# Gated attention kernel: the last weight's low parts taken off GpSimd and built by accumulating transfers, with smaller moves around it

## The chip, the cores and the metric

One Trainium2 chip, one program on its 8 cores. Each core has five engines that run their own instruction lists and wait for one another by semaphores: TensorE (PE, matrix products into PSUM; its weight loads are PEld in the profile), VectorE (DVE), ScalarE (ACT), GpSimd (POOL) and SyncE (SP, which here only issues transfers). The metric is device time in microseconds of the slowest core: 91.43 us before, the median of 3 runs (90.89 to 91.51).

## The reference, cut to what matters

```python
q = (x @ WQ_w + WQ_b).reshape(Bx, Lx, nh, d)      # x: 4 x 1024 x 512, 16 heads of 64
k = (x @ WK_w + WK_b).reshape(Bx, Lx, nh, d)
ak = (ax @ WK_w + WK_b).reshape(Bx, 1, nh, d)     # ax: one condition row per batch
av = (ax @ WV_w + WV_b).reshape(Bx, 1, nh, d)
pad_k = jnp.pad(k, ((0, 0), (1, 1), (0, 0), (0, 0)))
k_shift = jnp.stack([pad_k[:, t:Lx + t] for t in range(3)], axis=3)
K = concat([akb, k_shift]); V = concat([avb, k_shift])   # 4 keys per token: condition, left, own, right
alphas = softmax(einsum('blhd,blhjd->blhj', q, K) / 8)
att = einsum('blhj,blhjd->blhd', alphas, V)
out = x + att @ WO_w + WO_b
```

Every token attends to four things only: the condition row and the tokens left, own and right. The values are the keys of the same tokens, except for the condition, which has its own value av.

## The kernel before, in words

A core has half of one batch, 512 tokens, worked in two halves h = 0, 1 of 256 tokens. The 1024 channels lie in 8 tiles c of 128. Products are made nearly exact in three passes: every operand is split into a high part (rounded to fp32r) and a low part (the rest), and high x high, low x high and high x low are summed (`three_passes`, L306; 4 matmuls a pass). The high part of a weight tile is one ScalarE copy (`weight_high`, L460), its low part one GpSimd or VectorE subtraction, raw minus high (`weight_low`, L720 and L558).

Order of the work on TensorE: keys and queries of half 0, tile by tile; keys and queries of half 1, with the score collections and the spreading of the softmax weights of half 0 between them (`collect_scores`, `spread_weights`); then the output product. For the output, `output_of(h, c, t)` issues three matmuls for channel tile c and 128 tokens t: attention high x wo high, attention high x wo low, attention low x wo high. It waits for the wo tile's low part only at h = 0, t = 0.

VectorE multiplies query by three shifted keys (`score_terms`, L570), sums half 0's terms of the first `SUMMED` = 6 tiles itself (`sum_scores`), does the softmax (`logits_shifted`, `softmax_weights`), makes the weighted values (`value_terms`, L594) and the low part of the attention (`value_low`, L610). GpSimd adds the three taps (`pair_taps`, `add_value`). ScalarE brings keys out of PSUM (`keys_out`, L472) and makes the high part of the attention (`value_high`, L498). The value of the condition is a row product with wv: four tiles on VectorE (`cond_value_of`), four as a GpSimd product and a ScalarE sum (`cond_product`, L731; `cond_sum`, L489). VectorE then forms `cond_value_biased` and `key_to_value` from it (`cond_differences`, L623), which the first `value_terms` reads.

Weights, wv, wo and x (for the residual) pass through a ring of 8 raw slots, in the order of `ITEMS`: SP issues a load when the slot's earlier tile has been used (`load`, L265). wo tile c takes slot c behind wv tile c; the residual's tile t takes slot t behind wo tile t. The output bias is added to the residual by one accumulating transfer that GpSimd issues (`add_bias`, L750): 128 partitions x 4 x 512, 1 MB.

No planner sets the order: each engine's list is written out by hand, and the ends of the three functions `_` of vector, gpsimd and scalar are these lists.

## Time and profile before

| | us |
|---|---|
| median of 3 runs | 91.43 |
| profiled execution, its own time | 91.94 |
| its span, first to last instruction, core 0 | 90.1 |
| spans of the eight cores | 88.3 to 90.1 |
| busy on core 0: PE, DVE, POOL, ACT | 83.1, 64.8, 59.6, 38.1 |

The granted TensorE clock is full speed in all 40 slices. A busy time is a sum over the whole span; what bounds a stage is read from the waits at its end. In a timeline row the columns are start, duration, engine, line, operation, out<-in, and in brackets the idle time before it with what ended that; rows of one kind in a stretch are merged (x2). A row of ScalarE, VectorE or GpSimd can overlap the next one by up to a tenth of a microsecond, so that spacing, not duration, adds up.

### The profile page before, as it was taken

How to read it: one execution, taken by the hardware profiler on the slowest of the kernel's cores; microseconds unless marked ns; L12 is line 12 of the kernel's file. 1: busy time of each engine (PE TensorE's matmuls, PEld its weight loads, DVE VectorE, ACT ScalarE, POOL GpSimd, SP SyncE). 2: the span in 40 equal slices, each digit the busy share in tenths (PEclk: the TensorE clock that was granted, in tenths of full speed). 3: DMA queues.
4: the chain of work that ended last, by engine and by line, in shares of the span. 5: the costliest groups of instructions: out<-in, count | busy, mean ns of one | idle time of the engine just before them, and what ended most of it. 6: DMA issues, size and time to landing. Idle time of an engine off the chain costs nothing.

```text
span 90.1 us, 1595 instructions; the slowest of 8 cores (88.3 to 90.1 us)
## 1 busy us (share of the span) xinstructions
PE 83.1 (92%) x598; PEld 72.1 (80%) x598; DVE 64.8 (72%) x94; ACT 38.1 (42%) x91; POOL 59.6 (66%) x61
## 2 busy tenths in 40 slices
PE   5997889999999999999997999997999999997960
PEld 4774789999999997999993999985788856785730
DVE  1064244678656993299989999998593999999760
ACT  6326298744877313779662233134300042334000
POOL 0140099999999909939699999999441379993000
PEclk9999999999999999999999999999999999999999
DMA  2959998999999997977763000000000997000173
GB/s 16 316 112 292 304 280 213 192 193 312 176 251 332 337 217 254 307 148 217 153 200 89 27 0 0 0 7 0 4 0 0 117 208 140 0 0 0 59 279 135
DMA packets 7592, 13.25 MB, mean 147 GB/s; under 512 B 1056, under 2 KB 1312, under 8 KB 7584
## 3 DMA queue, kind: packets, MB, share of 16 engines
q1 hardware_dynamic: 7056, 12.10, 49.9%
q0 software_dynamic: 528, 1.05, 7.0%
q8 instruction: 5, 0.08, 0.4%
q14 instruction: 3, 0.02, 0.1%
HBM read 12.10 MB, written 1.05 MB: 146 GB/s over the span
## 4 chain that ended last, share of the span: by engine, by line
PE 45%; POOL 19%; DVE 16%; DMA 8%; issue 4%; SPq 2%; ACT 1%; DVEq 1%; POOLq 0%
PE ps_q L313 16%; PE ps_k L313 15%; DMA raw<-in_wk 8%; POOL wo_lo L723 7%; DVE value_terms_apart L600 6%; POOL pair_value L740 5%; POOL value L747 5%; DVE wk_lo L612 5%; DVE value L607 2%; DVE x_raw L600 2%; PE ps_o L375 2%; PE ps_k L402 2%; PE ps_o L398 2%; PE ps_o L402 2%; PE ps_o L399 2%
## 5 line engine op out<-in xcount | busy, mean ns | idle before, releaser
L723 POOL TENSOR_TENSOR wk_lo<-raw,wk_hi 128x512 fp32r<-128x512 f32 x8 | 10.4, 1300 | 9.6 <-ACT wk_hi L463 9.6
L600 DVE SCALAR_TENSOR_TENSOR value_terms_apart<-keys,key_to_value,ps_s 128x768 f32<-128x768 f32 x12 | 12.0, 1005 | 1.3 <-PE ps_s L388 1.3
L740 POOL TENSOR_TENSOR pair_value<-value_terms_apart 128x256 f32<-128x256 f32 x11 | 9.2, 835 | 4.6 <-DVE value_terms_apart L600 4.6
L313 PE MATMUL ps_q<-x_hi,wq_hi 128*128 128x256 f32 x64 | 10.8, 288 | 0.6 <-ACT wq_hi L463 0.6
L723 POOL TENSOR_TENSOR wo_lo<-raw,wo_hi 128x512 fp32r<-128x512 f32 x8 | 10.3, 1295 | 1.4 <-ACT wo_hi L463 1.4
L313 PE MATMUL ps_k<-x_hi,wk_hi 128*128 128x258 f32 (+1 forms) x64 | 10.7, 287 | 0.3 <-ACT wk_hi L463 0.3
L487 ACT ACTIVATE keys<-ps_k,neg_cond_key 128x257 f32<-128x257 f32 (+1 forms) x16 | 7.6, 473 | 7.7 <-PE ps_k L313 7.7
L313 PE MATMUL ps_k<-x_hi,wk_lo 128*128 128x258 f32 (+1 forms) x64 | 10.6, 285 | 0.1
L313 PE MATMUL ps_k<-x_lo,wk_hi 128*128 128x258 f32 (+1 forms) x64 | 10.7, 284 | 0.0
L313 PE MATMUL ps_q<-x_hi,wq_lo 128*128 128x256 f32 x64 | 10.5, 283 | 0.0
L313 PE MATMUL ps_q<-x_lo,wq_hi 128*128 128x256 f32 x64 | 10.4, 282 | 0.0
L313 PEld LDWEIGHTS ps_q<-x_hi,wq_hi 128*128 128x128 f32 x64 | 8.8, 189 | 2.0 <-ACT wq_hi L463 1.1
L582 DVE SCALAR_TENSOR_TENSOR score_terms_apart<-ps_q,biases,keys 128x768 f32<-128x768 f32 x8 | 8.1, 1013 | 3.1 <-PE ps_q L313 3.1
L502 ACT ACTIVATE wk_hi<-value,cond_value_biased 128x256 fp32r<-128x256 f32 x8 | 4.1, 511 | 13.8 <-DVE value L607 7.0
L313 PEld LDWEIGHTS ps_k<-x_hi,wk_hi 128*128 128x128 f32 x64 | 9.2, 193 | 0.8 <-ACT wk_hi L463 0.5
L723 POOL TENSOR_TENSOR wq_lo<-raw,wq_hi 128x512 fp32r<-128x512 f32 x7 | 9.2, 1307 | 0.0
L313 PEld LDWEIGHTS ps_k<-x_hi,wk_lo 128*128 128x128 f32 x64 | 8.9, 190 | 0.4 <-POOL wk_lo L723 0.4
L747 POOL TENSOR_TENSOR value<-pair_value,value_terms_apart 128x256 f32<-128x256 f32 x11 | 8.2, 745 | 1.4
L313 PEld LDWEIGHTS ps_k<-x_lo,wk_hi 128*128 128x128 f32 x64 | 8.9, 189 | 0.2
L313 PEld LDWEIGHTS ps_q<-x_hi,wq_lo 128*128 128x128 f32 x64 | 8.8, 189 | 0.2 <-DVE wq_lo L561 0.2
L313 PEld LDWEIGHTS ps_q<-x_lo,wq_hi 128*128 128x128 f32 x64 | 8.8, 188 | 0.0
L612 DVE SCALAR_TENSOR_TENSOR att_lo<-value,cond_value_biased,att_hi 128x256 fp32r<-128x256 f32 x8 | 6.3, 787 | 1.9 <-ACT att_hi L502 1.8
(85 smaller groups left out, 165.9 us busy)
## 6 DMA issues: line engine op xcount, KB each, us to landing
raw<-in_wk SPq DMA_DIRECT2D x8, 256.0 KB, 6.7
raw<-in_wq SPq DMA_DIRECT2D x8, 256.0 KB, 6.7
raw<-in_wv SPq DMA_DIRECT2D x8, 256.0 KB, 7.9
raw<-in_wo SPq DMA_DIRECT2D x8, 256.0 KB, 4.6
x_raw<-in_xT SPq DMA_DIRECT2D x4, 258.0 KB, 6.2
raw<-in_x SPq DMA_DIRECT2D x4, 256.0 KB, 3.2
raw<-in_bo POOLq DMA_DIRECT2D x1, 1024.0 KB, 10.3
out<-raw SPq DMA_DIRECT2D x3, 256.0 KB, 2.2
```

The costliest lines, as they stand in the source:

```text
L313: mm = pe.matmul(dst, stat[a](k), mov[b](k), start=(a, b, k) == (0, 0, 0), stop=(a, b, k) == (1, 0, KC - 1))
L375: mm = pe.matmul(logits[h][g * STRIP:(g + 1) * STRIP, 0:taps], collect[:, 0:STRIP], src[:, 0:taps, group(g)], start=first, stop=c == NC - 1)
L398: pe.matmul(dst, hi, w_hi["o"][:, c, :], start=c == 0, stop=False)
L402: mm = pe.matmul(dst, lo, w_hi["o"][:, c, :], start=False, stop=c == NC - 1)
L487: act.activation(dst, src, ACT.Identity, bias=neg_cond_key[:, c:c + 1]).then_inc(k_ready, 1)
L502: act.activation(att_hi[h][:, c, :], value[:, SEQ[h, c] % VALS, :], ACT.Identity, bias=cond_value_biased[:, c:c + 1]).then_inc(att_hi_read ...
L582: dve.scalar_tensor_tensor(dst, each_tap(ps_q[n % 2][:, 0:HALF]), bq[:, c:c + 1], window(c, h), ALU.add, ALU.mult).then_inc(score_term_rea ...
L600: dve.scalar_tensor_tensor(value_term[n % V_SLOTS], window(c, h), key_to_value[:, c:c + 1], alpha, ALU.add, ALU.mult).then_inc(value_term_ ...
L612: dve.scalar_tensor_tensor(att_lo[h][:, c, :], value[:, SEQ[h, c] % VALS, :], cond_value_biased[:, c:c + 1], att_hi[h][:, c, :].bitcast(F3 ...
L723: pool.tensor_tensor(w_lo[w][:, c, :], raw_slot(item), w_hi[w][:, c, :].bitcast(F32), ALU.subtract).then_inc(w_low_pool, 1)
L740: pool.tensor_tensor(pair_value[:, n % PAIRS, :], own[:, 0, :], own[:, 1, :], ALU.add).then_inc(pair_ready, 1)
L747: pool.tensor_tensor(value[:, seq % VALS, :], pair_value[:, n % PAIRS, :], value_term[seq % V_SLOTS][:, 2, :], ALU.add).then_inc(pool_valu ...
```

## The change

- wo's low parts. GpSimd's eight subtractions are gone. ScalarE, right after each wo high part, writes minus the high part into `w_lo["o"]` (`minus_high`), and GpSimd issues two transfers of four wo tiles each that add wo itself onto it (`wo_lows`): minus high plus raw. They are issued after `add_value(0, 1)` and `add_value(0, 3)`. TensorE waits for one of two semaphores `wo_low`. The residual's loads wait for `wo_minus_high`.
- ScalarE takes wo tiles two per step only for c < 2, then one, behind `value_high`; its exponential and half 1's first keys now stand ahead of all four `cond_sum`.
- The small condition differences go from VectorE to GpSimd (four 128x8 operations).
- The low part of wk's first tile goes from GpSimd to VectorE. `SUMMED` is 7: one more `sum_scores` on VectorE, one collection fewer on TensorE. On VectorE two `cond_value_of`, `score_terms(1, 3)` and `score_terms(1, 7)` stand elsewhere.
- Transfers: SP waits for x's first piece before it issues the biases and everything behind them. x's rows are padded from 258 to 264 columns and each piece lies contiguous in memory. The 256 KB table `spread` and the table `collect` become one table of 84 KB, loaded behind q tile 3; ScalarE makes the four 128x128 pieces of `spread` from it.

```diff
-DVE_LOW = [("q", 0)]
-POOL_LOW = [i for i in SPLIT if i not in DVE_LOW]
+DVE_LOW = [("k", 0), ("q", 0)]
+POOL_LOW = [i for i in SPLIT if i not in DVE_LOW and i[0] != "o"]
+WO_TILES = NC // 2
-SUMMED = 6
+SUMMED = 7
 # SP
+                    if before[0] == "o":
+                        sp.wait_ge(wo_minus_high, before[1] + 1)
-                sp.dma_start(x_raw[:, h, k, :], xT[h, :, k, :]).then_inc(x_in[h][n], 16)
+                sp.dma_start(x_raw[:, h, k, :], xT[h, n]).then_inc(x_in[h][n], 16)
...
             load_x(0, 1)
+            sp.wait_ge(x_in[0][0], 16)
             sp.dma_start(biases[:], biases_in).then_inc(small_in, 16)
...
-                if item == ("q", 1):
-                    sp.dma_start(collect[:], collect_in).then_inc(collect_in_sb, 16)
+                if item == ("q", 3):
+                    sp.dma_start(tables[:], tables_in).then_inc(tables_in_sb, 16)
-                if item == ("v", 1):
-                    sp.dma_start(spread_raw, spread_in).then_inc(spread_in_sb, 16)
 # ScalarE
+            def minus_high(c):
+                act.activation(w_lo["o"][:, c, :], raw_slot(("o", c)), ACT.Copy, scale=-1.0).then_inc(wo_minus_high, 1)
...
-            act.activation(spread[:], spread_raw, ACT.Copy).then_inc(spread_ready, 1)
-            for c in POOL_COND[:2]:
-                cond_sum(c)
+            for g in range(GROUPS):
+                act.activation(spread[:, g, :], strip_spread, ACT.Copy, scale=in_strip[:, g:g + 1]).then_inc(spread_ready, 1)
             exp_of(0)
             for c in range(NC):
                 keys_out(1, c)
                 if c == 0:
-                    for cc in POOL_COND[2:]:
+                    for cc in POOL_COND:
                         cond_sum(cc)
-                for item in islice(ahead, 2):
-                    weight_high(item)
                 if c >= 3:
                     value_high(0, c - 3)
+                for item in islice(ahead, 2 if c < 2 else 1):
+                    weight_high(item)
+                    minus_high(item[1])
 # VectorE
+                    dve.wait_ge(key_to_value_ready, 1)      # ahead of value_terms(h, 0)
-                for cc in {5: (0,), 6: (1, 2, 3)}.get(c, ()):
-                    cond_value_of(cc)
+                if c in (5, 6):
+                    cond_value_of(c - 5)
+            cond_value_of(2)
             logits_shifted(0)
+            cond_value_of(3)
             softmax_weights(0)
             score_terms(1, 0)
-            cond_differences()
             score_terms(1, 1)
             value_terms(0, 0)
             score_terms(1, 2)
             value_terms(0, 1)
+            score_terms(1, 3)
             value_low(0, 0)
-            score_terms(1, 3)
...
             value_terms(0, 7)
+            score_terms(1, 7)
             value_low(0, 5)
-            score_terms(1, 7)
 # GpSimd
+            def wo_lows(n):
+                tiles = slice(n * WO_TILES, (n + 1) * WO_TILES)
+                pool.wait_ge(wo_minus_high, tiles.stop)
+                pool.dma_start(w_lo["o"][:, tiles, :], wts["o"][tiles].rearrange("c p n -> p c n"),
+                               accum_op=ALU.add).then_inc(wo_low[n], 16)
...
-            for c in range(3):
-                weight_low(next(lows))
+            cond_keys_less_bias()
+            cond_differences()
             for h, c in POOL_SUMS:
                 pair_taps(h, c)
                 add_value(h, c)
-                for item in lows:
-                    weight_low(item)
-                    break
+                if (h, c) in ((0, 1), (0, 3)):
+                    wo_lows((1, 3).index(c))
```

GpSimd's list from the products with the condition on (`raw<-raw,cond`). Before:

```order
L734 TENSOR_TENSOR raw<-raw,cond 128x512 [waits cond_in,raw_in7]
L723 TENSOR_TENSOR wo_lo<-raw,wo_hi 128x512 [waits w_hi_ready] x3
L740 TENSOR_TENSOR pair_value<-value_terms_apart 128x256 [waits value_term_ready]
L747 TENSOR_TENSOR value<-pair_value,value_terms_apart 128x256 [waits pair_ready]
L723 TENSOR_TENSOR wo_lo<-raw,wo_hi 128x512 [waits w_hi_ready]
L740 TENSOR_TENSOR pair_value<-value_terms_apart 128x256 [waits value_term_ready]
```

The same place in the change:

```order
L743 TENSOR_TENSOR raw<-raw,cond 128x512 [waits cond_in,raw_in7]
L749 TENSOR_TENSOR cond_key<-biases,neg_cond_key 128x8 [waits neg_cond_ready,small_in]
L751 TENSOR_TENSOR cond_key<-cond_key,biases 128x8 [waits pool_step]
L757 TENSOR_TENSOR key_to_value<-cond_key,cond_value 128x8 [waits pool_step,cond_summed,wv_used]
L758 TENSOR_TENSOR cond_value_biased<-cond_value,biases 128x8
L770 TENSOR_TENSOR pair_value<-value_terms_apart 128x256 [waits value_term_ready]
L777 TENSOR_TENSOR value<-pair_value,value_terms_apart 128x256 [waits pair_ready]
L770 TENSOR_TENSOR pair_value<-value_terms_apart 128x256 [waits value_term_ready]
L777 TENSOR_TENSOR value<-pair_value,value_terms_apart 128x256 [waits pair_ready]
L763 DMA wo_lo<-in_wo 128x4x512 [waits wo_minus_high]
L770 TENSOR_TENSOR pair_value<-value_terms_apart 128x256 [waits value_term_ready]
```

The three subtractions ahead of the first pair and the one behind each sum are gone; four small operations stand ahead, and a transfer stands behind the second sum (another behind the fourth).

ScalarE's list from the exponential of half 0 (`expd`) to half 1's third keys (`keys`). Before:

```order
L491 ACTIVATE raw,cond_value<-raw 128x512 [waits cond_product_ready] x2
L496 ACTIVATE expd<-expd 128x256 [waits shifted_ready]
L487 ACTIVATE keys<-ps_k,neg_cond_key 128x256 [waits k_done]
L491 ACTIVATE raw,cond_value<-raw 128x512 [waits cond_product_ready] x2
L463 ACTIVATE wo_hi<-raw 128x512 [waits raw_in0]
L463 ACTIVATE wo_hi<-raw 128x512 [waits raw_in1]
L487 ACTIVATE keys<-ps_k,neg_cond_key 128x256 [waits k_done]
L463 ACTIVATE wo_hi<-raw 128x512 [waits raw_in2]
L463 ACTIVATE wo_hi<-raw 128x512 [waits raw_in3]
L487 ACTIVATE keys<-ps_k,neg_cond_key 128x256 [waits k_done]
```

The same place in the change:

```order
L513 ACTIVATE expd<-expd 128x256 [waits shifted_ready]
L504 ACTIVATE keys<-ps_k,neg_cond_key 128x256 [waits k_done]
L508 ACTIVATE raw,cond_value<-raw 128x512 [waits cond_product_ready] x4
L477 ACTIVATE wo_hi<-raw 128x512 [waits raw_in0]
L480 ACTIVATE wo_lo<-raw 128x512
L477 ACTIVATE wo_hi<-raw 128x512 [waits raw_in1]
L480 ACTIVATE wo_lo<-raw 128x512
L504 ACTIVATE keys<-ps_k,neg_cond_key 128x256 [waits k_done]
L477 ACTIVATE wo_hi<-raw 128x512 [waits raw_in2]
L480 ACTIVATE wo_lo<-raw 128x512
```

The exponential no longer stands behind two sums, and between two keys there are now four copies where there were two.

## Rows read from the trace of the kernel before

**Rows 1.** The page's first part: span, then busy time, share, instructions of TensorE.

```profile
span 90.1 us, 1595 instructions; the slowest of 8 cores (88.3 to 90.1 us)
PE 83.1 (92%) x598; PEld 72.1 (80%) x598; DVE 64.8 (72%) x94; ACT 38.1 (42%) x91; POOL 59.6 (66%) x61
```

**Rows 2.** The chain of waits in order of time: start, length, what.

```profile
3.07 7.58 DMA raw<-in_wk
...
33.54 1.22 PE ps_o L375 x24
...
43.91 1.02 DVE value_terms_apart L600
...
61.89 1.02 DVE x_raw L582
...
68.26 0.23 PE ps_q L402
68.49 0.39 PE ps_s L386 x4
```

**Rows 3.** Timeline of ScalarE, 4 to 41 us.

```profile
4.27 0.73 ACT L470 ACTIVATE x_hi<-x_raw 128x258 fp32r<-128x258 f32 x2
...
35.30 0.63 ACT L491 ACTIVATE raw<-raw 128x512 f32<-128x512 f32 x1 [3.37 <-POOL raw L734]
...
37.17 0.40 ACT L496 ACTIVATE expd<-expd 128x256 f32<-128x256 f32 x1
...
39.67 1.14 ACT L463 ACTIVATE wo_hi<-raw 128x512 fp32r<-128x512 f32 x2
40.72 0.45 ACT L487 ACTIVATE keys<-ps_k,neg_cond_key 128x256 f32<-128x256 f32 x1
```

**Rows 4.** The page's transfers: queue, count, KB each, us from issue to landing.

```profile
raw<-in_x SPq DMA_DIRECT2D x4, 256.0 KB, 3.2
raw<-in_bo POOLq DMA_DIRECT2D x1, 1024.0 KB, 10.3
```

**Rows 5.** Windows: stretch, length, busy time of each engine, clock, DMA share, GB/s.

```profile
4.50:5.50 1.00, 1.00 (x4) 0.71 (x4) 0.78 (x1) 0.50 (x2) 1.00 (x1) 1.00 0.22 27
22.50:25.00 2.50, 2.50 (x23) 2.50 (x22) 1.62 (x3) 1.85 (x5) 2.50 (x3) 1.00 0.96 181
26.00:29.00 3.00, 3.00 (x28) 3.00 (x27) 1.98 (x2) 2.35 (x6) 3.00 (x4) 1.00 0.98 313
```

**Rows 6.** Timeline of GpSimd, 33 to 68 us.

```profile
33.98 5.03 POOL L734 TENSOR_TENSOR raw<-raw,cond 128x512 f32<-128x512 f32 x4 [2.68 <-DMA raw<-in_wv]
...
46.51 1.29 POOL L723 TENSOR_TENSOR wo_lo<-raw,wo_hi 128x512 fp32r<-128x512 f32 x1
47.76 0.91 POOL L740 TENSOR_TENSOR pair_value<-value_terms_apart 128x256 f32<-128x256 f32 x1
48.74 0.73 POOL L747 TENSOR_TENSOR value<-pair_value,value_terms_apart 128x256 f32<-128x256 f32 x1
...
63.40 0.83 POOL L747 TENSOR_TENSOR value<-pair_value,x_raw 128x256 f32<-128x256 f32 x1
66.49 1.42 POOL L755 DMA_DIRECT2D raw<-in_bo  x1 [2.27 <-issue]
```

**Rows 7.** Timeline of VectorE, 40 to 43 us.

```profile
41.59 0.15 DVE L628 TENSOR_TENSOR cond_key<-biases,neg_cond_key 128x8 f32<-128x8 f32 x1
41.78 1.16 DVE L631 TENSOR_TENSOR key_to_value<-cond_key,cond_value_biased 128x8 f32<-128x8 f32 x1
```

**Rows 8.** Windows of the 2.27 us ahead of GpSimd's transfer.

```profile
64.75:65.15 0.40, 0.40 (x4) 0.31 (x3) 0.00 (x0) 0.40 (x2) 0.00 (x0) 1.00 0.05 20
65.15:66.49 1.34, 1.34 (x7) 1.12 (x6) 1.13 (x3) 0.14 (x1) 0.00 (x0) 1.00 0.00 0
```

**Rows 9.** Line 755 alone: the transfer's time to landing on cores 2, 3, 1.

```profile
DMA to landing us min/median/max: 8.7/8.7/8.7
...
DMA to landing us min/median/max: 9.0/9.0/9.0
...
DMA to landing us min/median/max: 9.4/9.4/9.4
```

More of the change, by code:

```diff
@@ L186, in build @@
         w_low_pool = sem("w_low_pool")
+        wo_minus_high = sem("wo_minus_high")
+        wo_low = [sem(f"wo_low{n}") for n in range(NC // WO_TILES)]
         x_hi_ready = sem("x_hi_ready")
@@ L666, in _ @@
             x_low(1)
-            weight_low(next(lows))
+            for _ in DVE_LOW:
+                weight_low(next(lows))
             x_low(2)
@@ L758, in _ @@
             lows = iter(POOL_LOW)
-            for _ in range(len(POOL_LOW) - NC):
-                weight_low(next(lows))
+            for item in lows:
+                weight_low(item)
             second_x_low()
@@ L816 @@
         own = {
-            "xT": np.stack([part.T.reshape(KC, P, XCOLS).transpose(1, 0, 2) for part in halves]),
+            "xT": np.stack([np.pad(part.T.reshape(2, KC // 2, P, XCOLS).transpose(0, 2, 1, 3), [(0, 0)] * 3 + [(0, XPAD - XCOLS)])
+                            for part in halves]),
             "x": row[:TOK].reshape(TILES, P, C),
@@ L827 @@
     wide = {"k": ap["wk"], "q": ap["wq"], "o": ap["wo"], "v": ap["wv"], "x": ap["x"]}
-    build(nc, ap["xT"], wide, ap["cond"], ap["bo"], ap["biases"], ap["collect"], ap["spread"], out)
+    build(nc, ap["xT"], wide, ap["cond"], ap["bo"], ap["biases"], ap["tables"], out)
     got = run(nc, in_maps, core_ids=list(range(CORES)))
```

61 lines of the change are left out of this document (34 added, 27 removed).

## The prediction

> **What bounds the kernel now.** I read the top of the page first: span 90.1 us on the slowest core, TensorE 92% busy, GpSimd 66% [rows 1]. Such a share says little here, because TensorE's matmuls overlap and each stage has its own limit. The chain of waits tells the stages [rows 2]. It starts with a load: the second wk tile is issued at 3.07 and takes 7.58 us. Then TensorE is on the chain without a break until about 43 us. At 43.91 the chain changes hands: VectorE's first `value_terms`, then, turn by turn, GpSimd's sums and its wo subtractions, up to `score_terms(1, 7)` at 61.89. Behind that come the last score collection, the softmax of half 1, and TensorE's spreading at 68.49, which is ready together with the last output matmul ahead of it (68.26). From there to the end, 90.07 - 68.49 = 21.6 us, the order of work is the same in both kernels. So the time changes by what the start and the arrival at the spreading of half 1 change by.
>
> **The start.** Before, SP issues wk tile 1 at 3.07. Now it waits for x's first piece, which was in by 4.27 [rows 3], so that, with one issue of 0.47 for the biases between, wk tile 1 goes out at about 4.75. It landed at 10.65; a load on quiet queues needs 3.2 us [rows 4], so the later issue need not be the last to end: 4.75 + 3.2 is 7.95. Whether the transfers ahead of it gain from the hold cannot be seen. From 4.5 to 5.5 us hardly any data moves (27 GB/s [rows 5]); closing that gap wholly would be 1.0 us, and 1.7 us is the loss if wk tile 1 simply moves with its issue. I take nothing for either. x's rows move at 181 GB/s in the stretch that is mostly x, weights at 313 [rows 5]. A piece of 258 KB takes 1.4 us by the one and 0.8 by the other; padding and contiguity may give all of the 0.6 or none. I take a third, 0.2 us off. The low part of wk tile 0 on VectorE costs nothing: GpSimd did nothing else before wk tile 1 came, and VectorE waits for wq then.
>
> **The collection** dropped on TensorE is a third of 1.22 us [rows 2], 0.4 us. The added `sum_scores` lies in VectorE's wait for the next query tile.
>
> **Up to the first value_terms.** GpSimd's condition products wait 2.68 us for wv and run 33.98 to 39.01 [rows 6]. The 256 KB of `spread` that were ahead of wv are gone: at 313 GB/s 0.8 us. The last product ends at 38.2, its ScalarE sum 0.66 later (39.67 - 39.01 before), at 38.9. The exponential, once behind two sums (35.30 to 37.17), is not later than before. ScalarE then makes four copies where it made two; two took 39.67 to 40.72 [rows 3], so 0.525 each and 2.1 for four. The second keys of half 1 start at 41.0 (before 40.72) and are out at 41.5, `score_terms(1, 1)` follows, and `value_terms(0, 0)` one spacing of 0.93 behind it: 42.4 against 43.91. The three small operations that stood on VectorE took 2.2 us there, 40.78 to 42.94, because two of them waited for GpSimd's subtractions: 1.16 us for one, 0.15 for the one that met none [rows 7]. On GpSimd four of them lie between 38.9 and 42.4; even at 0.9 us each they only just fill that gap. The third keys come after four more copies: 41.0 + 0.35 + 2.1 + 0.45 = 43.9, so `value_terms(0, 1)` starts at 44.8, where it stood two spacings behind 43.91, at 45.8. The gain shrinks from 1.5 to 1.0 us: ScalarE is late next.
>
> **GpSimd in the value stage.** Eight subtractions of 1.29 us go, 10.3 us; five of them stood between the sums. What comes is two transfers. The only one of this kind in the trace, of the same shape and size, shows 1.42 us, with 2.27 us ahead of it in which GpSimd had nothing to wait for [rows 6]. I count both as GpSimd's, 3.7 us. In the gap 8 KB move (20 GB/s over 0.40 us, then 0 [rows 8]) though no load of the kernel is under way; I read it as instructions fetched at the first use, and spare the second transfer the 0.93 us up to 65.15. The Trainium skill's Perfetto Trace Analysis, in its section on SWDGE, says that such a transfer has no start marker and ends in the profile when the last core has written its descriptors. That agrees with the row, and would make the whole gap GpSimd's.
>
> A pair and a sum take 1.7 us, 47.76 to 49.47 [rows 6]. Then:
> - (0, 1) is summed at 45.8 + 1.7 = 47.5. First transfer: 47.5 + 2.27 + 1.42 = 51.2.
> - (0, 2) and (0, 3): 3.3 us more, 54.5. The second transfer also needs the eighth minus-high copy. That stands behind `value_high(0, 2)`: 52.9 + 0.45 + 1.05 = 54.4. Both arrive together.
> - Second transfer: gap 1.34, issue 55.9, GpSimd free at 57.3.
> - (0, 4) at 59.0, its high and low parts 1.0, `value_terms(0, 7)` 0.93: `score_terms(1, 7)` at 60.9 against 61.89. GpSimd would give the spreading 1.0 us back.
>
> **When the low parts land.** The bias transfer took 10.3 us from issue to landing on core 0 [rows 4], 8.7, 9.0 and 9.4 on three others [rows 9]; I take 9.2. The first wo transfer lands at 49.8 + 9.2 = 59.0, before TensorE, which can be at the first output product no sooner than 59.5 (2.4 us before 61.89: the 1.0 of waiting and the 0.4 of the collection off 60.9). The second lands at 55.9 + 9.2 = 65.1. From tile 4 on TensorE waits for it. Then come 4 + 1 output groups, 15 matmuls of 0.23 us, 3.45 us, and the spreading at 68.55 instead of 68.49. This is the later of the two paths, so the gain of GpSimd is not seen.
>
> A sentence apart for a page: DMA: Bandwidth & Descriptors in the Trainium skill, section on the anatomy of a SWDGE transfer, fits 2.0 us + bytes / 436e3 per transfer, 4.4 us for 1 MB; by it the sum would stop at GpSimd's path (last rival below). The bias transfer's 8.7 to 10.3 speak against it.
>
> **Sum.** Start -0.2, spreading +0.1, rest 0: 0.1 us less. The profiled execution took 91.94, 0.5 above the median; set against the median, 91.43 - 0.1 = **91.3**. With the collection, the copies and the landing each off by half a microsecond its own range is 90.4 to 92.2.
>
> **The rivals.**
> - *The transfers are dearer, slower than before.* Both pay the whole gap and the second takes core 0's 10.3: 54.5 + 2.27 + 10.3 = 67.1, the spreading at 70.5, 2.0 us late: 93.3 with the start. For it: the gap is seen on one transfer only, and here loads of all cores and the first wo transfer share the queues. It decides from a landing at 66.0 on. If GpSimd were held until the data move it would be worse still.
> - *The gap is not GpSimd's.* Each transfer holds it 1.42 us. Then (0, 3) is summed at 52.3, the second transfer lands near 61.7, and `score_terms(1, 7)` follows its query tile at 59.5, 2.4 us earlier: 89.0 with the start. Against it: nothing else can fill 2.27 us on an engine with its waits met.
> - *The hold opens the start.* The idle 1.0 us of the loads closes: 90.3. For it: wk tile 1 takes 7.58 us where 3.2 is possible. Against: what is held was queued behind what should gain.
> - *The low parts land early.* SP moves 1 MB at 313 GB/s in 3.4 us; with 3.2 less 0.8 of fixed time that is 5.8 us, the landing 61.7, and GpSimd's path is the bound, 1.0 us less: 90.3. Page and rows differ most here.
>
> **How the numbers follow.** Forecast 0.38, dearer transfers 0.27, gap not GpSimd's 0.15, open start 0.12, early landing 0.08. A measurement of this kernel tells about 1% (0.9 us) from no change. Faster by more: the last three, nearly whole, 0.33. Slower by more: the second and the forecast's upper end, 0.33. Within: 0.34. The range goes from the cheap transfer to somewhat past the dear one, 89.1 to 93.9.
>
> **What would show it.** GpSimd's wo transfers with about 2.3 and 1.3 us idle ahead of them; `value_terms(0, 0)` near 42.4; `score_terms(1, 7)` near 60.9; a TensorE wait of 1 to 3 us at the low product of output tile 4, released by the transfer at about 65; VectorE's small operations gone. Wrong is the forecast if wk tile 1 lands more than 0.7 us off 10.65, if no such wait is there, or if the second transfer lands after 66.

## The result: the slowest core later, most cores earlier

The changed kernel took 92.59 us (median of four, 91.87 to 93.62) against 91.34: ratio 1.0116, interval 1.0059 to 1.0173, 1.2% slower. The forecast was 0.1 us faster. A ratio here is the kernel's time over that of the kernel before, run beside it, with its 95% interval in brackets. This one rests on three executions. Run again unaltered the changed kernel gave 1.0008 (0.9972 to 1.0044, as g1) and 1.0028 (0.9994 to 1.0063, as k4), from ten and nine executions; weighted by their number the three make 1.003. So the first 1.2% was mostly an unlucky draw, and what is left is within 1%. The interesting part is under that small number: the mean over all cores fell by 0.55 us, and the slowest core did not keep it. It was lost again in four places: the order ahead of the last softmax costs every core the same, and three losses show on some cores only.

A ratio compares the executions within 1.5% of their kernel's fastest in which no die ran at a lower clock; means, slowest cores and counts of low cores leave out only executions in which two or more cores of a die ran at a mean clock near 0.84.

The page of the slowest core, top and clock; columns as in [rows 1]:

```profile
span 90.5 us, 1586 instructions; the slowest of 8 cores (87.4 to 90.5 us)
PE 83.4 (92%) x590; PEld 72.9 (81%) x590; DVE 62.6 (69%) x93; ACT 42.2 (47%) x102; POOL 51.2 (57%) x58
PEclk9997599999999999999999999999999999999998
wo_lo<-in_wo POOLq DMA_DIRECT2D x2, 1024.0 KB, 9.8
raw<-in_bo POOLq DMA_DIRECT2D x1, 1024.0 KB, 10.2
```

ScalarE's share rose from 42% to 47% and GpSimd's fell from 66% to 57%; the others changed little. Now the cores, span and mean granted clock:

```profile
core 0: 90.5 us, clock 0.977
core 1: 88.0 us, clock 1.000
core 4: 87.6 us, clock 1.000
core 7: 89.3 us, clock 0.981
```

Six of eight are at 87.4 to 88.5, where all eight were at 88.3 to 90.1 before. Two ran at a lower mean clock. The chain of waits of core 0 (start, duration, what), beside [rows 2]:

```profile
1.17 4.75 DMA x_raw<-in_xT
5.95 0.43 ACT x_hi L487
6.40 0.77 DVE x_lo L584 x2
7.17 0.61 DVE wk_lo L578
7.82 0.80 PE ps_k L327 x2
...
59.43 1.24 PE ps_q L327 x9
60.67 0.48 issue
61.15 1.02 DVE x_raw L599
62.16 1.30 DVE att_lo L630 x2
63.46 0.34 DVE peak L643
...
64.70 0.41 ACT att_hi L519
65.11 0.10 issue
65.20 0.47 PE ps_o L412
```

Between 7.82 and 60.67 every row of the chain is TensorE. The turn-taking of VectorE and GpSimd that ran from 43.91 to 61.89 is gone. Stage by stage, means over the eight cores of the profiled execution, in brackets lowest and highest:

| stage, us | before | changed |
|---|---|---|
| to the third `neg_cond_key` (third key product done) | 15.95 (15.4 to 16.5) | 15.77 (14.8 to 17.3) |
| from there to `score_terms(1, 7)` | 44.78 (44.4 to 45.5) | 43.81 (43.80 to 43.81) |
| to half 1's maximum | 1.71 | 2.24 |
| to the spreading of half 1 | 4.72 (4.67 to 4.77) | 4.69 (4.60 to 5.35) |
| from there to the end of the last `value_low` | 15.44 | 15.51 |

The second line is the gain: 43.81 on all eight cores, TensorE without a wait. The third holds a loss of 0.53 us that every core has: `score_terms(1, 7)` now stands ahead of `value_low(0, 5)`, and two low parts lie between it and the maximum of half 1. The first and the fourth line hide losses of single cores in their upper ends.

**Loss 1, the start.** On core 0 x's first piece was copied at 5.95 instead of 4.27. TensorE then stood idle for 1.33 us (`ps_k L327 <- ACT x_hi L487`), and the third key product came 0.96 late. Windows of core 0 (columns as in [rows 5]):

```profile
6.00:8.00 2.00, 1.27 (x5) 0.89 (x6) 1.60 (x4) 1.60 (x5) 0.00 (x0) 0.96 0.29 93
8.00:10.00 2.00, 2.00 (x8) 1.81 (x9) 1.13 (x4) 0.34 (x2) 0.00 (x0) 0.50 1.07 193
10.00:12.00 2.00, 2.00 (x12) 1.86 (x12) 0.00 (x0) 1.16 (x2) 0.47 (x1) 0.68 0.83 284
```

After a stretch in which TensorE was busy 1.27 us of 2, its clock is at 0.50 (1.2 GHz) until about 11.2; 8 matmuls fit in two microseconds. The DMA engines are at 0.29 from 6 to 8 us. Core 7 shows the same. A late x alone does not do it: core 2 of the same execution copied x's first piece at 5.67, TensorE idled 0.79 us there, and its clock stayed at full speed.

**Loss 2, the second transfer of wo.** GpSimd's timeline on core 0:

```profile
47.55 0.73 POOL L777 TENSOR_TENSOR value<-pair_value,value_terms_apart 128x256 f32<-128x256 f32 x1
48.22 1.42 POOL L763 DMA_DIRECT2D wo_lo<-in_wo  x1
49.58 0.90 POOL L770 TENSOR_TENSOR pair_value<-value_terms_apart 128x256 f32<-128x256 f32 x1
...
54.87 1.30 POOL L763 DMA_DIRECT2D wo_lo<-in_wo  x1 [2.08 <-ACT wo_lo L480]
55.69 1.24 POOL L770 TENSOR_TENSOR pair_value<-value_terms_apart 128x256 f32<-128x256 f32 x1
...
62.06 0.73 POOL L777 TENSOR_TENSOR value<-pair_value,x_raw 128x256 f32<-128x256 f32 x1
62.72 1.29 POOL L785 DMA_DIRECT2D raw<-in_bo  x1
```

No gap stands ahead of any of the three transfers; the only idle time is 2.08 us for ScalarE's eighth minus-high copy. The second one lands late enough to stop TensorE at output tile 4:

```profile
64.10 0.40 PE L416 MATMUL ps_o<-wo_hi,att_lo 128*128 128x512 f32 x1
65.20 0.47 PE L412 MATMUL ps_o<-wo_hi,att_hi 128*128 128x512 f32 x1 [0.71 <-ACT att_hi L519]
```

The row names ScalarE, but by count of the groups this is tile 4, whose attention high part was ready at 59.2. So it waits for the transfer, and the copy that ended at 65.09 came last by chance. Where no copy was near, the profile names the transfer (e1 below).

**Loss 3, the end.** An instruction fetch by DMA has moved from 82 to 84 us to the last microseconds of the span or behind it, on some cores. It is told with m1 below.

### The profile page after: what moved, and what is told of

Read it like the earlier page. It is cut to its first block, busy times and chain, and to the rows that moved or that the text cites. A ratio compares the mean times of both kernels' runs of the same rounds, so it can differ in the third digit from the quotient of the medians.

```text
span 90.5 us, 1586 instructions; the slowest of 8 cores (87.4 to 90.5 us)
## 1 busy us (share of the span) xinstructions
PE 83.4 (92%) x590; PEld 72.9 (81%) x590; DVE 62.6 (69%) x93; ACT 42.2 (47%) x102; POOL 51.2 (57%) x58
## 4 chain that ended last, share of the span: by engine, by line
PE 68%; DVE 18%; DMA 5%; issue 3%; ACT 1%; DVEq 1%; SPq 0%
PE ps_q L327 26%; PE ps_k L327 26%; DMA x_raw<-in_xT 5%; DVE wk_lo L630 5%; DVE value_terms_apart L618 5%; PE ps_o L389 4%; DVE value L625 2%; DVE x_raw L618 2%; PE ps_k L416 2%; PE ps_o L333 2%; DVE att_lo L630 1%; PE ps_o L412 1%; PE ps_k L413 1%; PE ps_k L412 1%; DVE x_raw L599 1%
## 5 line engine op out<-in xcount | busy, mean ns | idle before, releaser
L770 POOL TENSOR_TENSOR pair_value<-value_terms_apart 128x256 f32<-128x256 f32 x11 | 9.7, 886 | 13.0 <-DVE value_terms_apart L618 13.0
L732 POOL TENSOR_TENSOR wk_lo<-raw,wk_hi 128x512 fp32r<-128x512 f32 x7 | 9.0, 1292 | 11.7 <-ACT wk_hi L477 11.7
L327 PE MATMUL ps_k<-x_hi,wk_hi 128*128 128x258 f32 (+1 forms) x64 | 10.7, 286 | 1.3 <-ACT x_hi L487 1.3
L327 PE MATMUL ps_q<-x_hi,wq_hi 128*128 128x256 f32 x64 | 11.0, 291 | 0.0
L327 PE MATMUL ps_k<-x_hi,wk_lo 128*128 128x258 f32 (+1 forms) x64 | 10.8, 288 | 0.2 <-DVE wk_lo L578 0.2
L327 PE MATMUL ps_k<-x_lo,wk_hi 128*128 128x258 f32 (+1 forms) x64 | 10.7, 285 | 0.0
L327 PEld LDWEIGHTS ps_k<-x_hi,wk_hi 128*128 128x128 f32 x64 | 9.1, 191 | 1.9 <-issue 1.7
L327 PE MATMUL ps_q<-x_hi,wq_lo 128*128 128x256 f32 x64 | 10.6, 286 | 0.0
L327 PE MATMUL ps_q<-x_lo,wq_hi 128*128 128x256 f32 x64 | 10.6, 285 | 0.0
L327 PEld LDWEIGHTS ps_q<-x_hi,wq_hi 128*128 128x128 f32 x64 | 9.1, 193 | 1.1 <-issue 0.9
L327 PEld LDWEIGHTS ps_k<-x_hi,wk_lo 128*128 128x128 f32 x64 | 9.0, 194 | 0.4 <-DVE wk_lo L578 0.4
L327 PEld LDWEIGHTS ps_k<-x_lo,wk_hi 128*128 128x128 f32 x64 | 9.0, 190 | 0.2 <-DVE x_lo L584 0.2
L327 PEld LDWEIGHTS ps_q<-x_lo,wq_hi 128*128 128x128 f32 x64 | 9.1, 194 | 0.0
L327 PEld LDWEIGHTS ps_q<-x_hi,wq_lo 128*128 128x128 f32 x64 | 9.1, 194 | 0.0
L416 PE MATMUL ps_k<-wo_hi,wk_lo 128*128 128x512 f32 x16 | 6.7, 417 | 0.5 <-DVE wk_lo L630 0.4
L333 PE MATMUL ps_o<-att_lo 128*128 128x512 f32 x14 | 6.1, 591 | 1.1 <-DVE value L668 1.1
## 6 DMA issues: line engine op xcount, KB each, us to landing
raw<-in_bo POOLq DMA_DIRECT2D x1, 1024.0 KB, 10.2
```

The lines of the kernel that those rows point to most:

```text
L327: mm = pe.matmul(dst, stat[a](k), mov[b](k), start=(a, b, k) == (0, 0, 0), stop=(a, b, k) == (1, 0, KC - 1))
L333: pe.matmul(ps_o[0][:], warm, warm.unsqueeze(1).to_broadcast([P, C // P, P]), start=True, stop=True)
L416: mm = pe.matmul(dst, lo, w_hi["o"][:, c, :], start=False, stop=c == NC - 1)
L732: pool.tensor_tensor(w_lo[w][:, c, :], raw_slot(item), w_hi[w][:, c, :].bitcast(F32), ALU.subtract).then_inc(w_low_pool, 1)
L770: pool.tensor_tensor(pair_value[:, n % PAIRS, :], own[:, 0, :], own[:, 1, :], ALU.add).then_inc(pair_ready, 1)
```

## The experiments

"Mean" is the mean over cores and executions of the span, "slowest" that of each execution's slowest core. The executions of the kernel before that ran beside gave a mean of 88.7 to 89.0 and a slowest of 89.4 to 89.8.

**e1, e2, e3, e4: one part of the change undone each.**

```diff
-            sp.wait_ge(x_in[0][0], 16)                        # e1
-XPAD = 264                                                    # e2, and xT as before
+XPAD = XCOLS
-DVE_LOW = [("k", 0), ("q", 0)]                                # e3
+DVE_LOW = [("q", 0)]
-                if (h, c) in ((0, 1), (0, 3)):                # e4, and three lows ahead, no minus_high
-                    wo_lows((1, 3).index(c))
+                for item in lows:
+                    weight_low(item)
+                    break
```

> The changed kernel without the wait for x's first part on SP's queue; all else as in the change. Theory H (the hold): in the changed kernel the two cores whose first part of x was copied after 5.4 us had TensorE idle around 5.2 to 7.8 us and a granted clock of 0.50 from about 7.8 to 11.1 us, because the hold lets every late landing of x delay key tile 1 as well; without it key tile 1 is issued at 3.07 again, the clock stays above 0.99 on all cores, and the slowest core gains the 1.0 us that its second key product lost: 91.3 us less about 1, so 90.2 to 90.8. Theory P (the padded, contiguous x itself lands late, hold or no hold): x is still copied after 5.4 us on some core and the clock still falls there; 91.8 to 92.8. Theory K (the low part of key tile 0 moved to VectorE leaves the idle time): as under P, the clock still falls on one or two cores. Theory W (the two transfers of wo on GpSimd disturb the later stages): no change against the changed kernel, 92.3.

Measured: 1.0052 (1.0019 to 1.0086), mean 88.45, slowest 90.0.

> The changed kernel with x laid out and transferred as before (258 columns, part of a longer row), the hold kept. Theory P: the first part of x is copied at 4.3 to 5.05 us on all cores, as in the kernel before, no core's clock falls, 90.2 to 90.8. Theories H, K: some cores still copy it after 5.4 us and lose the clock; 91.8 to 93. Theory W: 92.3, with the gain of the middle missing as now.

Measured: 0.9952 (0.9912 to 0.9992), mean 88.16, slowest 89.4.

> The changed kernel with the low part of key tile 0 back on GpSimd, the hold kept. Theory K: TensorE's low product of key tile 0 starts with its other two (about 0.4 us earlier on a late core, 7.4 instead of 7.82), the idle time before it goes, and the clock stays up on all cores: 90.5 to 91.3. Theory H: the idle time ahead of x (1.33 us on the slowest core) and the late key tile 1 remain, and a core or two still loses the clock: 91.8 to 92.8. Theory P: as H.

Measured: 0.9954 (0.9909 to 0.9998), mean 88.22, slowest 89.3.

> The changed kernel with wo's low parts computed by GpSimd again (three ahead of the value sums, one behind each), no transfer of wo by GpSimd and no copy of minus the high part; everything else as in the change. What the transfers are worth by themselves: from the third key product to the last score terms the changed kernel takes 43.81 us on every core, TensorE dense, against 44.8 to 45.5 before. Theory T (that gain comes from the transfers): the stretch goes back to 44.5 or more and the slowest core is 0.7 to 1.5 us longer than the changed kernel's, other things equal: 93. Theory D (it comes from the dropped collection, 0.4, and from the small differences and the new order on VectorE): the stretch stays at 43.8 to 44.0 and the time is that of the changed kernel, 92.3. Theory W (the transfers cost): 91.3 or less.

Measured: 0.9978 (0.9939 to 1.0016), mean 88.33, slowest 89.5. The middle stage took 43.55 to 43.81 on all cores with GpSimd's subtractions back. Theory T falls and D stands: the 1.0 us of the middle does not come from the transfers. What is left is the dropped collection, the small differences on GpSimd and the order on VectorE; no run parts these three. On core 3 of e4 the stretch starts and ends with these rows, 43.80 apart:

```profile
15.44 0.17 ACT L489 ACTIVATE neg_cond_key<-ps_k 128x1 f32<-128x1 f32 x1 [0.99 <-PE ps_k L322]
59.24 1.02 DVE L593 SCALAR_TENSOR_TENSOR x_raw<-ps_q,biases,keys 128x768 f32<-128x768 f32 x1 [0.48 <-issue]
```

Of H, P and K none came out as written: e2 and e3 gained alike and e1 did not, and in each of the four, two or three of 80 cores had a mean clock below 0.99. In e4's trace core 6 had x copied at 4.19; TensorE idled 1.48 us at 7.1 and its clock was 0.50 from 9.5 to 12.9. So a late x is not the only way to lose the clock. e1's trace settled loss 2: core 0, where the transfer issued at 53.57 was the longer of two landings (9.7 and 10.9 us):

```profile
62.80 0.40 PE L415 MATMUL ps_o<-wo_hi,att_lo 128*128 128x512 f32 x1
64.61 0.47 PE L411 MATMUL ps_o<-wo_hi,att_hi 128*128 128x512 f32 x1 [1.42 <-DMA wo_lo<-in_wo]
DMA to landing us min/median/max: 9.7/10.3/10.9
```

Over all traces the wo transfers landed 8.3 to 11.7 us behind their issue. TensorE wants tile 4 9.5 us behind the issue when nothing holds it (core 1 of the change: 53.03 and 62.49). One core of eight waits in the first trace of the change, four, six and seven in those of e1, e2 and e3, up to 1.65 us (e2, core 3).

**g1, g2: the change again, and the second transfer earlier.** g2 differs by one number:

```diff
-                for item in islice(ahead, 2 if c < 2 else 1):
+                for item in islice(ahead, 2 if c < 3 else 1):
```

> The changed kernel once more, unaltered, beside the other three, so that all are measured on one chip. Its three executions so far gave 91.87 to 92.92. If that was a fair sample: ratio to before 1.007 to 1.015, the mean of the slowest core's span about 90.0 (before 89.55), the mean over all cores 88.4 (before 88.8), and two or three of a hundred cores below a mean clock of 0.99. If the sample was unlucky, as its like in three variants (0.995, 0.995, 1.005) suggests: ratio 0.995 to 1.005.

Measured: 1.0008 (0.9972 to 1.0044), mean 88.23, slowest 89.6; 4 of 96 cores low.

> The changed kernel with one number altered: ScalarE makes two high parts and two minus-high copies behind key product 2 of the second half as well, so that copy 8 ends about 50.5 instead of 54.57 and the second transfer of wo can issue behind the value sum of (0,3), near 52.8 instead of 54.87 (core 0's clock). Theory L (the second transfer lands 9.4 to 11.3 us after its issue, and where that is over 9.4 TensorE waits at output tile 4): no core waits there any more; from the last score terms to the spreading of half 1 every core takes 6.8 us, where the changed kernel's slowest took 7.58 and others up to 8.5; the mean over cores falls by 0.2 to 0.4 and the slowest core by 0.4 to 0.9, ratio 0.990 to 0.998. Theory S (the slowest core is set by the start alone): within 0.2 of the changed kernel. The rival against L: an earlier issue delays GpSimd's sums of (0,4), and those of ScalarE, and the landing takes as much longer: no difference.

Measured: 0.9897 (0.9861 to 0.9932), mean 87.95, slowest 88.9. In its trace (core 0) the transfer needs no copy any more and TensorE does not stop at tile 4:

```profile
50.57 1.29 POOL L763 DMA_DIRECT2D wo_lo<-in_wo  x1
61.92 0.39 PE L416 MATMUL ps_o<-wo_hi,att_lo 128*128 128x512 f32 x1
62.15 0.39 PE L412 MATMUL ps_o<-wo_hi,att_hi 128*128 128x512 f32 x1
```

From the maximum to the spreading it is 4.60 to 4.71 on all cores (the change: 4.60 to 5.35 in its first trace, e1 up to 6.05, e2 up to 6.22). Theory L holds: beside the change run again (g1) the ratio is 1.1% lower, the mean 0.28 us and the slowest core 0.7 us (medians of all executions 90.66 and 91.45). So the late landing costs about 0.3 us in the mean and 0.7 on the slowest core; it is not the whole loss. The rival against L was half right: over the traces of all kernels with the early issue, the second transfer is issued 2.1 us sooner and lands 0.9 us sooner (9.5 to 11.7 us behind its issue, mean 10.6, against 8.4 to 11.1, mean 9.4). That is enough: TensorE waits over 0.1 us at tile 4 on 4 of 56 cores instead of 31 of 64.

**g3, g4, j1: both start edits undone, alone and with two more.** g4 and j1 are the same kernel; it has g2's number and

```diff
-            value_low(0, 6)
             logits_shifted(1)
+            value_low(0, 6)
             value_low(0, 7)
```

> The changed kernel with both undone, x laid out as before and the low part of key tile 0 on GpSimd; the hold and the rest kept. Each by itself gave 0.995. If the two act on different things (where x lands, and how soon TensorE gets the low part), together they give more: ratio 0.988 to 0.993. If each was only the scatter of the start and of the landing of wo's second half: 0.993 to 0.998, and as the changed kernel measured again beside it.

Measured: 0.9963 (0.9924 to 1.0002), mean 88.17, the same as e2, e3 and g1: what e2 and e3 gained by themselves had been scatter, and what padding and low part of key tile 0 do is too small for these times. In the traces the middle stage is 43.80 to 43.81 with padded x (e1, e3, k3) and 43.72 to 43.73 without (g3, g4, j1), 0.08 us.

> As the run before, with the earlier second transfer, and VectorE's low part of (0,6) moved from ahead of the second half's score maximum into its wait for the exponential. Theory L and the chain of the softmax: the maximum starts 0.4 us earlier on every core, so the spreading of half 1 does where no transfer holds it, and no core waits at output tile 4; from the last score terms to that spreading 6.4 to 6.5 us instead of 6.8; mean over the cores 87.4 to 87.7, slowest 88.3 to 88.8, ratio 0.983 to 0.990. If the low part of (0,6) becomes what TensorE waits for at output tile 6: 6.8 as now.

Measured: 0.9822 (0.9768 to 0.9876) from three executions; and on another chip, as j1:

> The best variant so far (x laid out as before, low part of key tile 0 on GpSimd, earlier second transfer, low part of (0,6) behind the maximum) once more, beside the three that alter it. Its first measurement: ratio 0.982, mean over cores 87.2 in three executions. Expected 0.980 to 0.988, mean over cores 87.2 to 87.5.

Measured: 0.9931 (0.9886 to 0.9975), mean 88.05 (before 88.99 there). 0.982 was again a small sample. The medians of the executions that the means count, 91.44 against 91.54, differ by less than the ratio does, and the slowest core gained 0.2 us (89.6 against 89.8). VectorE's rows (g4, core 0) show the moved low part behind the exponent's input, and the maximum waiting for TensorE alone; from `score_terms(1, 7)` to the maximum 1.81 instead of 2.24:

```profile
59.56 0.48 DVE L630 SCALAR_TENSOR_TENSOR att_lo<-value,cond_value_biased,att_hi 128x256 fp32r<-128x256 f32 x1
60.43 0.42 DVE L643 TENSOR_REDUCE peak<-ps_o 128x64 f32<-128x256 f32 x1 [0.40 <-PE ps_o L389]
60.89 0.42 DVE L645 SCALAR_TENSOR_TENSOR expd<-peak,ps_o 128x256 f32<-128x256 f32 x1
61.23 0.48 DVE L630 SCALAR_TENSOR_TENSOR att_lo<-value,cond_value_biased,att_hi 128x256 fp32r<-128x256 f32 x1
```

The spreading then comes 4.76 behind the maximum instead of 4.60, so 0.27 of the 0.43 arrives.

**j2, j3, j4: that kernel without the hold; with `WARM = 12`; with GpSimd's wo low parts.**

> That variant without the wait for x's first part on SP's queue. Theory H2 (the hold brings part of the start's gain, since key tile 1 and what follows no longer share the DMA engines with x): the third key product is done 0.2 to 0.4 us later in the mean over cores, ratio 0.984 to 0.992. Theory N (the hold does nothing in the mean; the start's gain of about 0.5 us comes from the constants' transfer behind query tile 3 instead of query tile 1): within 0.002 of the run beside it. Theory H (the hold costs, through the clock): no core below a mean clock of 0.99, and 0.976 to 0.982.

Measured: 0.9945 (0.9905 to 0.9984), mean 88.30 (j1 88.05), slowest 89.1 (j1 89.6), low cores 1 of 96 (j1 5 of 96). Here the hold makes the mean better and the slowest worse.

> That variant with 12 instead of 10 warm-up matmuls on TensorE ahead of the first key product. Theory C (a core whose clock falls is one where TensorE stood idle between the last warm-up, near 5.2, and x's first part, and then between its parts; the lost 1 to 2 us make it the slowest of eight in a good part of the executions): no core of the 96 is below a mean clock of 0.99 (3 or 4 of 96 in the changed kernel), the executions at 91 to 93 vanish, and the slowest core's mean span falls by 0.1 to 0.4, at a cost of 0.2 to 0.4 us on those cores where x is early. Rival: the clock falls on what TensorE does from 6 to 10 us, which waits for query tile 0 and x's second part; two more matmuls ahead change nothing in that, 1 to 4 of 96 cores are low again and the mean rises by 0.2.

Measured: 0.9921 (0.988 to 0.9962) from five executions, but the median of all 12 was 92.26, where j1 had 91.44; 4 of 88 cores low. Theory C falls: in its trace the lowest clock was on core 2, where the warm-up ran to 6.55 without a gap and TensorE idled 1.7 us at 10.6, before key tile 1.

> That variant with wo's low parts computed by GpSimd as in the kernel before, no transfer of wo by GpSimd, no copy of minus the high part. Theory O (the two transfers bring at best 0.3 us in the spans, and cost 0.2 us outside them, where the time beyond the slowest span was 1.81 with GpSimd's low parts and 2.0 with the transfers, up to 3.3 in one execution): time beyond the span 1.80 to 1.85 in all executions, ratio within 0.003 of the variant with transfers, and less scatter. Theory T2 (once they are issued early, the transfers are worth what the change wanted): ratio 0.004 to 0.010 higher than the variant's.

Measured: 0.9924 (0.9883 to 0.9964), the same as j1; 7 of 96 cores were low. Once well placed, transfers and subtractions are worth the same. But the time beyond the span went up to 2.68 here too, without any transfer of wo: theory O's cause was wrong.

**k1 to k4: the hold alone in the kernel before, the constants moved there, the early transfer without the hold, the change a third time.** Edits: k1 adds the hold's line to the kernel before; k2 makes `("q", 1)` there `("q", 3)`; k3 is g2 without the hold.

> The kernel before with one line added, SP's wait for x's first part ahead of the biases. Over all executions so far, without those in which a whole die was slow, a core's mean clock was under 0.99 in 3 of 744 cases in the kernel before, in 3 of 176 in variants of the change without the hold, and in 37 of 888 with it. Theory H3 (the hold lowers the mean, since the first tiles share the DMA engines with less, and makes single cores lose the clock, since on a core with a late x everything behind it is late too): the mean over cores is 88.4 to 88.6 (before 88.8 to 89.0), 2 to 6 of 96 cores are below 0.99 and these are 1.5 to 2.5 us longer; ratio 0.998 to 1.004. Rival (the low clocks come from the rest of the change, the kept hold being chance): at most 1 of 96, ratio 0.995 to 0.998. Second rival (the hold does nothing): as the kernel before in both.

Measured: 0.9963 (0.9935 to 0.9991), mean 88.23 against 88.69, 1 of 80 cores low. The hold gains 0.46 us in the mean, half of it kept by the slowest (89.17 against 89.41). Theory H3 expected 2 to 6 of 96 low cores; one of 80 is the rival's count.

> The kernel before with the constants of the collection transferred behind query tile 3 instead of query tile 1, nothing else. Theory N (the start's gain of about 0.5 us in the mean over cores, third key product at 15.3 to 15.8 instead of 15.95, comes from this transfer having left the queue ahead of key tile 2): mean over cores 88.3 to 88.5 and ratio 0.993 to 0.997. Rival (it is the x layout or chance): ratio 0.998 to 1.002.

Measured: 1.0033 (1.0001 to 1.0065), mean 88.91. Theory N falls.

> The changed kernel without the hold and with the earlier second transfer of wo, x padded and the low part of key tile 0 on VectorE as in the change. With the hold this was 0.990. Theory H3: fewer low clocks, 0 to 2 of 96, a mean over cores 0.2 to 0.4 higher than with the hold (88.1 to 88.3), ratio 0.992 to 0.997, and from the last score terms to the spreading of half 1 never over 7.0 us. Rival (no hold is simply better): 0.984 to 0.989.

Measured: 0.9944 (0.9911 to 0.9977), mean 88.10, 1 of 96 low; maximum to spreading 4.60 to 4.61.

> The changed kernel unaltered a third time, for its ratio: 1.012 from three executions, then 1.001 from ten. If the first was an unlucky draw: 0.997 to 1.005, mean over cores 88.1 to 88.3, 3 to 7 of 96 cores below 0.99. If chips differ: 1.008 or more.

Measured: 1.0028 (0.9994 to 1.0063), mean 88.23, 3 of 88 low.

**m1, m2: TensorE's program ten matmuls longer.** In the change the profiled core 4 ended at 87.6; behind that its DMA queues show one more packet, a fetch of 16 KB of instructions (first row below), and m1's core 4 shows its own at about 79.4, far inside (second):

```diff
-            warm_up(WARM)
+            warm_up(2 * WARM, C // 2)
```

```profile
q8 instruction: 1, 0.02, 1.6%
```

```profile
q8 instruction: 1, 0.02, 1.8%
```

> The changed kernel with its ten first warm-up matmuls of 512 columns made as twenty of 256, so that TensorE's program is ten matmuls longer at the same work (the change had made it eight shorter). In the kernel before, a fetch of 16 KB of instructions falls at 82 to 84 us on every core; in the changed kernel it falls behind the last instruction, at 88.6 to 89.5 us, on some cores (2 of 8 in its first trace, 3 of 8 in its third), on others not at all, and the time beyond the slowest span is over 1.95 us in 9 of 27 executions (none of 128 before). Theory F (TensorE's program length puts the fetch at the end): with the longer program no fetch starts behind the last instruction, the time beyond the span is 1.75 to 1.92 in all executions, and the mean time falls by 0.2 against the changed kernel's; ratio 0.998 to 1.002. Rival (another engine's program decides, or the fetch is of no consequence): fetches behind the end on some cores again, and 3 to 5 of 12 executions over 1.95.

Measured: 0.996 (0.9917 to 1.0004), mean 88.21, slowest 89.2, and beyond the span 1.77 to 1.87 in all 12 executions. The last fetch came at 78.8 to 80.9 on all eight cores. Theory F holds.

> The changed kernel with that, the earlier second transfer of wo, and the low part of (0,6) moved into VectorE's wait for the exponential; padding, hold and the low part of key tile 0 as in the change. Theory L as before: mean over cores 87.5 to 87.8, from the last score terms to the spreading of half 1 6.5 to 6.6 us, ratio 0.980 to 0.988 if theory F holds, 0.986 to 0.993 if it does not. About 3 of 96 cores below a mean clock of 0.99, as in all variants with the hold.

Measured: 0.9915 (0.9863 to 0.9968), mean 87.58, slowest 88.8, beyond the span 1.74 to 1.83. Its ratio rests on five of its 12 executions.

Over all executions: in the change and its variants with TensorE's shorter program the time beyond the slowest span was 1.95 us or more in 55 of 158, at most 3.45; in the kernel before, k1, k2, m1 and m2 in none of 201, at most 1.92.

The same fetch can also fall inside the span, and there it costs more. In g1 the last transfers of core 4 and core 6 start alike, but a fetch falls between 85 and 88 us on core 4 only, and it ends 1.5 us later:

```profile
85.13 0.81 SPq L315 DMA_DIRECT2D out<-raw  x2
q8 instruction: 1, 0.02, 3.7%
core 4: 89.4 us, clock 0.986
```

```profile
85.18 0.81 SPq L315 DMA_DIRECT2D out<-raw  x2
core 6: 87.9 us, clock 1.000
```

In the 15 traces of the shorter program, 9 of 120 cores have the fetch start at 85.1 to 87.2 us, behind the last matmuls and inside the span. These nine need 23.0 to 23.6 us from the spreading of half 1 to the end; each of the other 111, and all 40 cores of the kernel before, k1, k2, m1 and m2, need 21.7 to 22.0. Six of the nine are the slowest of their eight. This is read from the traces; m1 and m2 agree with it, but no run was made for it alone.

The best versions are g2 and its kin (j1, k3, m2), with ratios 0.6 to 1.0% below 1. By the medians of the executions that the means count they are 0.1 to 0.9% faster than before (g2 90.66 against 91.51, j1 91.44 against 91.54, k3 90.99 against 91.18, m2 90.91 against 91.42); they differ by less than the measurement resolves.

## Why the prediction was right or wrong

The forecast was the sum of a start term (-0.2) and a landing (+0.1), with everything behind the landing at 0. Beside it what the first trace shows, each stage against the kernel before:

| us against before | forecast | core 0 | mean of eight |
|---|---|---|---|
| start, to the third key product | -0.2 | +0.96 | -0.18 |
| from there to `score_terms(1, 7)` | -1.0 | -1.70 | -0.97 |
| to half 1's maximum | 0 | +0.57 | +0.53 |
| to the spreading of half 1 | +1.1 | +0.57 | -0.03 |
| behind it | 0 | 0.0 | +0.15 |
| sum | -0.1 | +0.4 | -0.5 |

- **The start (-0.2): the step that failed.** I priced x's landing between -0.6 and 0, on one core, and allowed no loss. On core 0 of the change, its slowest core, x's first piece was copied at 5.95, the clock was 0.50 until 11.27, and the third key product came 0.96 late. The second wo transfer was issued 37.53 us behind that product on all eight cores, so it moved along. In the mean over cores the -0.2 was right (-0.18); the metric takes the worst of eight, and the change widened the spread of the cores from 0.57 to 0.83 (standard deviation). wk tile 1's high part was made at 10.82, near the 10.65 of my test, so the test was met while the time went elsewhere; SP had issued that tile at 6.31, not at 4.75. k1 prices the hold alone: -0.46 in the mean, -0.24 on the slowest. The rival "the hold opens the start" (0.12) was half right: the gain is in the mean.
- **The collection (-0.4).** It lies in the middle stage; not separable there from VectorE's order.
- **`value_terms(0, 0)` at 42.4.** It came at 43.20, with a start 0.96 late: right on core 0. On core 1 it came at 41.35 against 41.44, no gain: core 0's late wv, from which I read the gain, was peculiar to it.
- **The small differences cost nothing on GpSimd.** Right: 0.2 us each, at 36.94 to 40.18, covered.
- **The gap ahead of GpSimd's transfers (2.27 and 1.34): failed too; its error cancelled.** No transfer of the change had one, the bias transfer neither, though 2.27 us stood ahead of it before [rows 6]. The rival "the gap is not GpSimd's" (0.15) had this right, and its sum was wrong all the same: (0, 3) was summed at 52.8 (rival 52.3, forecast 54.5), but the issue waited for the eighth minus-high copy until 54.57, which the forecast had at 54.4. Forecast issue 55.9, measured 54.87. The Trainium skill, Perfetto Trace Analysis, section on SWDGE, says that the profile's interval ends with the descriptors; the 1.30 to 1.42 us agree, my reading of the gap from it did not. The 8 KB that moved in the gap I read as instructions fetched, and the traces bear that out better than what I made of it. On all eight cores of the kernel before, and of e4 and j4 with the same single transfer, the packet comes 1.7 to 2.0 us ahead of the transfer; in the change it comes behind the start of the bias transfer (core 0: 64.48 and 62.72), and no gap stands ahead of it. So the gap is not the transfer's. That it is the fetch's is not shown: with the same fetch ahead the gap was only 0.4 to 0.6 in e4 and at most 0.13 in j4, and no run moved the fetch alone.
- **`score_terms(1, 7)` at 60.9.** 61.15, with the late start; 58.6 to 60.7 on the others, where TensorE and not GpSimd set it. GpSimd's path, the "gain not seen", was never the bound.
- **The landing, 9.2 us behind the issue, at 65.1.** The mechanism was there on core 0: 65.1, a wait at tile 4, and the spreading on the timeline moved from 68.33 to 68.73, by 0.40 where 0.06 was forecast. That the time 65.1 fits was luck: the issue came 1.0 sooner (54.87) and the landing took 1.0 longer (10.2). And it was the later path on one core of eight only; on the other seven the spreading followed half 1's maximum by 4.60, whatever the transfer did. In the mean it costs the change about 0.3 us (g2 against g1). The Trainium skill's DMA: Bandwidth & Descriptors, section on the anatomy of a SWDGE transfer, fits 2.0 us + bytes / 436e3, an estimate of 4.4 us for 1 MB; the runs had 8.3 to 11.7, beside other traffic. The measurement decides, as the forecast had it.
- **The softmax of half 1: a term put at nothing.** Behind `score_terms(1, 7)` I had called the order "the same". It is not: two low parts lie between it and the maximum, 2.24 us instead of 1.71 in the mean, on all cores. j1's order brings it to 1.81, and 0.27 us of that reaches the spreading.
- **The end.** Not in the sum either: the program of TensorE is eight matmuls shorter, and an instruction fetch moved to the end. Beyond the span it costs about 0.2 us in the mean, inside the span 1.0 to 1.9 us on single cores.
- **The whole.** Range and "same" fit the repeated ratio of 1.003; the first measurement, 1.2% slower, is an unlucky draw of three. That the -0.1 comes near the repeats is luck: the middle gained 1.0 us, of which the sum let nothing through, and late starts, softmax, landing and end took most of it back.

Why single cores have a low clock more often is answered in part. Cores below a mean of 0.99, about 2 us longer: 3 of 1184 before, 1 of 80 with the hold alone (k1), none of 96 in k2, 4 of 272 in the change's variants without the hold, 40 of 976 in the change and its variants with it, 1 of 104 in m1 and m2. In the traces there are nine such cores. Five (e3 core 0, g1 core 4, j1 core 7, j4 core 4, k3 core 6) fell to 0.50 only at 86.3 to 87.7, when TensorE had ended its work, and all five have the late fetch: there the low clock does not make the core long, it marks a long end. The other four lost it at the start, and all four have the hold. Whether the hold does that is not shown: 1 of 80 with the hold alone fits either answer. Open is also what sets the length of TensorE's idle time at the start on one core in eight, and what more warm-up of another form would do by itself.

## What to carry to other kernels

With eight cores and the slowest counted, judge an edit by mean and spread: one that gains 0.5 us in the mean can lose it to one core in eight. Before placing an accumulating transfer, count back from its consumer by its slowest landing (here nearly 12 us for 1 MB, not 9) and see what its issue waits for; here one number in ScalarE's order was worth 0.3 us in the mean and 0.7 on the slowest core. When an edit changes the length of an engine's program, look where the instruction fetches fall. And measure again before explaining 1% from three executions: 1.012 became 1.001, and 0.982 became 0.993.

## What the runs showed of the hardware

- Shortening TensorE's program by eight matmuls moved the last 16 KB instruction fetch from 82 to 84 us (before, every core) to behind the last instruction (88.0 to 90.7 us) on some cores, 0.9 to 1.5 us long, with the whole time up to 3.45 us beyond the slowest span. On 9 of 120 cores it fell at 85.1 to 87.2 us, and the end of the span then took 23.0 to 23.6 us instead of 21.7 to 22.0. Ten matmuls more brought it to 79 to 81.
- A GpSimd transfer of 1 MB holds that engine 0.8 to 1.4 us (54.87 to the next sum at 55.69; 48.22 to 49.58) and no longer, and lands 8.3 to 11.7 us after its issue. Issued 2.1 us sooner, the second one landed 0.9 us sooner.
- TensorE's granted clock fell to 0.50 for 3.4 us on four cores of the traces, which had idled 0.92 us (change, core 7) and 1.33 us (core 0) before x came, 1.48 us at 7.1 (e4, core 6) and 1.71 us at 10.6 (j3, core 2). It stayed at full speed on cores that had idled 0.79 us (change, core 2), 1.18 us at 8.8 (j3, core 4) and 1.06 us at 10.5 (k2, core 6).
